# Scores of the last key block interleaved with the projection of q and k in a self-attention kernel

## What was changed

The key blocks' groups become (2), (1 and 3), (0) instead of (2 and 3), (1), (0). In the tensor program the first half of the projection moves from ahead of the first half of v to behind the scores of block 1, and in it each of the first four projection matmuls is followed by two of block 3's score matmuls on the other half of the rows. The signal for the second group's exponential moves into the projection. The exponentials are 512, 1024 and 1024 wide instead of 768, 768 and 1024, and GpSimd masks block 3 with the second group.

```diff
--- before.py
+++ after.py
@@ -89,10 +89,10 @@
         CONSTS = 16 * 2
 
 
-        AT, STEP = (0, 1024, 1792, 1792 + 256), (512, 384, 384, 384)
-
-
-        GROUPS = (((2, 0), (3, 256)), ((1, 0),), ((0, 0),))
+        AT, STEP = (0, 1024, 2048, 1024 + 384), (512, 512, 256, 512)
+
+
+        GROUPS = (((2, 0),), ((1, 0), (3, 384)), ((0, 0),))
 
         FILLS = (((3, 0),), ((2, 0),), ((1, 0), (0, 256)))
 
@@ -139,25 +139,29 @@
 
             def scores(v, g):
 
-                par = v % 3
                 if g == 0:
                     pe.wait_ge(ql_out, v + 1)
                     pe.wait_ge(kl_out, v + 1)
                 if v or g:
                     pe.wait_ge(exp_out, 3 * v + g)
                 for j, at in GROUPS[g]:
-                    ks, n = slice(j * T, (j + 1) * T), S - j * T
-                    for c, (k, q) in enumerate(((k_hi, q_hi), (k_hi, q_lo), (k_lo, q_hi))):
-                        for h in (0, 1):
-                            mm(st[:, h, at:at + n], k[HALF[h], par, ks], q[HALF[h], par, j * T:S],
-                               start=(c == 0), stop=False)
-                    if (j, at) == GROUPS[g][0]:
-                        for i in NEEDS[g]:
-                            pe.wait_ge(rows_in[i][v % 2], rows_of(v))
-                    for h in (0, 1):
-                        last = mm(st[:, h, at:at + n], ones_r[HALF[h], :], shift[HALF[h], v % 2, j * T:S],
-                                  start=False, stop=True)
-                last.then_inc(st_done, 1)
+                    if (g, j) == (1, 3) and has(v + 2):
+                        break
+                    for h, c in ((h, c) for c in range(4) for h in (0, 1)):
+                        if (h, c) == (0, 3) and (j, at) == GROUPS[g][0]:
+                            for i in NEEDS[g]:
+                                pe.wait_ge(rows_in[i][v % 2], rows_of(v))
+                        last = score(v, j, at, h, c)
+                if g != 1 or not has(v + 2):
+                    last.then_inc(st_done, 1)
+
+            def score(v, j, at, h, c):
+
+                par, ks, n = v % 3, slice(j * T, (j + 1) * T), S - j * T
+                if c == 3:
+                    return mm(st[:, h, at:at + n], ones_r[HALF[h], :], shift[HALF[h], v % 2, j * T:S], start=False, stop=True)
+                k, q = ((k_hi, q_hi), (k_hi, q_lo), (k_lo, q_hi))[c]
+                return mm(st[:, h, at:at + n], k[HALF[h], par, ks], q[HALF[h], par, j * T:S], start=(c == 0), stop=False)
 
             def sums(v):
                 pe.wait_ge(added, 4 * v + 4)
@@ -214,6 +218,7 @@
                         pe.wait_ge(kl_out, v)
                 else:
                     pe.wait_ge(qk_part, 2 * v + 2)
+                mixed = part == 0 and has(v - 2)
                 for c, (w, x) in enumerate(((w_hi, x_hi), (w_hi, x_lo), (w_lo, x_hi))):
                     for h in (0, 1):
                         qk = (h + part) % 2
@@ -223,6 +228,12 @@
                             last.then_inc(qk_part, 1)
                         if part == 1 and c == 2:
                             last.then_inc((q_done, k_done)[qk], 1)
+                        if mixed and c < 2:
+                            j, at = GROUPS[1][1]
+                            for n in (2 * c, 2 * c + 1):
+                                last = score(v - 2, j, at, 1 - h, n)
+                            if (c, h) == (1, 1):
+                                last.then_inc(st_done, 1)
 
             def bias():
 
@@ -243,8 +254,6 @@
                     scores(u, 0)
                 if has(u + 1):
                     maxima(u + 1, 0)
-                if has(u + 2):
-                    project(u + 2, 0)
                 if u == LAST - 1:
                     bias()
                     context_keys()
@@ -252,6 +261,8 @@
                     values(u + 1, 0)
                 if has(u):
                     scores(u, 1)
+                if has(u + 2):
+                    project(u + 2, 0)
                 if u == -2:
                     project(u + 2, 1)
                 if has(u + 1):
@@ -468,19 +479,20 @@
 
                 p, acc = probs[:, u % 2, :], p_sum[:, u % 2, :, :]
                 heads = lambda j, lo, hi: p[:, AT[j]:AT[j] + 2 * STEP[j]].rearrange(
-                    "p (h s) -> p h s", h=2)[:, :, lo:hi] if j < 3 else p[:, AT[2]:AT[2] + 2 * STEP[2]].rearrange(
-                    "p (h s) -> p h s", h=2)[:, :, 256 + lo:256 + hi]
+                    "p (h s) -> p h s", h=2)[:, :, lo:hi] if j < 3 else p[:, AT[1]:AT[1] + 2 * STEP[1]].rearrange(
+                    "p (h s) -> p h s", h=2)[:, :, 384 + lo:384 + hi]
                 pool.wait_ge(exp_out, 3 * u + part + 1)
                 if part == 0:
-                    causal(heads(2, 0, T), [[0, 2]])
-                    causal(heads(3, 0, T), [[0, 2]]).then_inc(masked, 1)
+                    causal(heads(2, 0, T), [[0, 2]]).then_inc(masked, 1)
                     return
                 if part == 1:
+                    causal(heads(3, 0, T), [[0, 2]])
                     causal(heads(1, 0, T), [[0, 2]]).then_inc(masked, 1)
                     pool.wait_ge(masked, 3 * u + 1)
                     if u >= 2:
                         pool.wait_ge(sum_done, u - 1)
                     nc.gpsimd.tensor_tensor(acc[:, :, T:], heads(1, T, 3 * T), heads(2, 0, 2 * T), ALU.add).then_inc(added, 1)
+                    pool.wait_ge(masked, 3 * u + 2)
                     pool.wait_ge(added, 4 * u + 1)
                     nc.gpsimd.tensor_tensor(acc[:, :, 2 * T:], acc[:, :, 2 * T:], heads(3, 0, T), ALU.add).then_inc(added, 1)
                     return
```

## What the kernel has to compute

```python
q = jnp.einsum('bse,hed->bhsd', x, Wq) + bq[None, :, None, :]
k = jnp.einsum('bse,hed->bhsd', x, Wk) + bk[None, :, None, :]
v = jnp.einsum('bse,hed->bhsd', x, Wv) + bv[None, :, None, :]
scores = jnp.einsum('bhsd,bhtd->bhst', q, k) / jnp.sqrt(jnp.float32(DH))
scores = jnp.where(causal[None, None, :, :], scores, -jnp.inf)
attn = jax.nn.softmax(scores, axis=-1)
out = jnp.einsum('bhst,bhtd->bhsd', attn, v)
...
return out @ Wo + bo
```

## Baseline

| what | value |
|---|---|
| median of 3 runs | 421.7 us (421.54 to 421.75) |
| the profiled execution, time | 420.25 us |
| the profiled execution, span | 418.5 us |
| busy PE / PEld / DVE / ACT / POOL | 383.1 / 276.6 / 307.4 / 237.4 / 239.7 us |
| mean granted TensorE clock | 0.976 |
| chain that ended last, share of PE / DVE / ACT | 77% / 11% / 6% |

### One profiled run, no edit

One profiled execution on the slowest core, in us unless ns is written; L12 is line 12 of the kernel. 1 busy time (PEld: TensorE's weight loads), 2 busy tenths in 40 slices (PEclk: granted clock), 3 DMA queues, 4 the chain that ended last, 5 costly groups with the idle time before them and its releaser, 6 DMA issues.

```text
span 418.5 us, 9900 instructions
## 1 busy us (share of the span) xinstructions
PE 383.1 (92%) x3698; PEld 276.6 (66%) x3698; DVE 307.4 (73%) x924; ACT 237.4 (57%) x352; POOL 239.7 (57%) x338
## 2 busy tenths in 40 slices
PE   3789999999999999999999999799999999998821
PEld 1587677776777767777677777667876865544410
DVE  0667888778887788887887788784536636789896
ACT  2356655566566665576655665464321356787941
POOL 3368785566655666666656667375825422132775
PEclk9989999999999999999999999899999999999985
DMA  7112011010103100000000000000000000000001
GB/s 254 22 8 53 3 17 27 4 8 5 5 4 80 26 1 3 2 4 3 1 2 2 2 3 2 0 2 3 3 0 2 2 2 0 2 2 2 25 27 52
DMA packets 41568, 6.96 MB, mean 17 GB/s; under 512 B 38320, under 2 KB 40240, under 8 KB 41392
## 3 DMA queue, kind: packets, MB, share of 16 engines
q1 hardware_dynamic: 41520, 6.32, 9.4%
HBM read 5.12 MB, written 1.05 MB: 15 GB/s over the span
## 4 chain that ended last, share of the span: by engine, by line
PE 77%; DVE 11%; ACT 6%; issue 3%; DMA 1%; SPq 0%; POOLq 0%; POOL 0%; DVEq 0%; ACTq 0%
PE banks L178 14%; PE banks L152 14%; PE banks L220 10%; PE banks L704 7%; PE banks L197 5%; PE banks L136 4%; PE banks L158 4%; PE banks L171 4%; PE banks L748 3%; PE banks L761 3%; PE banks L169 2%; PE banks L727 2%; ACT probs L292 1%; DVE unused L358 1%; PE banks L684 1%
## 5 line engine op out<-in xcount | busy, mean ns | idle before, releaser
L292 ACT ACTIVATE probs<-banks 128x768 f32<-128x768 f32 (+1 forms) x96 | 84.9, 885 | 106.4 <-PE banks L158 106.4
L358 DVE CUSTOM_DVE_ANT_0 unused<-banks,neg_mask 128x512 bf16<-128x512 f32 (+3 forms) x256 | 112.6, 487 | 27.6 <-PE banks L136 26.2
L457 POOL TENSOR_SCALAR_AFFINE_SELECT probs<-probs 128x256 f32<-128x256 f32 x128 | 51.1, 412 | 104.7 <-ACT probs L292 101.4
L178 PE MATMUL banks<-probs,v_nat 128*64 128x256 f32 (+3 forms) x512 | 74.5, 433 | 0.0
L178 PEld LDWEIGHTS banks<-probs,v_nat 128*64 128x64 f32 x512 | 36.6, 137 | 45.3 <-issue 40.4
L903 POOL TENSOR_TENSOR rstd<-var_e,halves 128x4 f32<-128x4 f32 (+1 forms) x16 | 14.4, 898 | 60.1 <-DVE var_e L979 59.8
L152 PE MATMUL banks<-q_hi,k_hi 64*128 64x256 f32 (+3 forms) x256 | 44.1, 336 | 1.6 <-ACT probs L292 1.6
L367 DVE SCALAR_TENSOR_TENSOR q_lo<-banks,bias_qk,q_hi 128x512 fp32r<-128x512 f32 x32 | 24.0, 751 | 28.4 <-ACT q_hi L311 28.4
L158 PE MATMUL banks<-shift,ones_r 64*128 64x256 f32 (+3 forms) x256 | 41.9, 320 | 1.5 <-DMA shift<-neg_max 1.5
L152 PE MATMUL banks<-q_lo,k_hi 64*128 64x256 f32 (+3 forms) x256 | 42.2, 322 | 0.0
L152 PE MATMUL banks<-q_hi,k_lo 64*128 64x256 f32 (+3 forms) x256 | 42.1, 321 | 0.0
(11 more groups left out here) (125 smaller groups left out, 833.9 us busy)
## 6 DMA issues: line engine op xcount, KB each, us to landing
shift<-neg_max SPq DMA_DIRECT2D x256, 0.5 KB, 2.0
attn_t<-w_qkv SPq DMA_DIRECT2D x1, 1344.0 KB, 7.2
attn_t<-xT SPq DMA_DIRECT2D x4, 256.0 KB, 7.4
x_s<-x_nat SPq DMA_DIRECT2D x1, 1024.0 KB, 5.0
wo_s<-wo SPq DMA_DIRECT2D x1, 512.0 KB, 4.2
out<-y_out SPq DMA_DIRECT2D x2, 256.0 KB, 2.8
out<-y_out SPq DMA_DIRECT2D x4, 128.0 KB, 1.7
neg_mask<-causal SPq DMA_DIRECT2D x1, 256.0 KB, 4.0
```

What stands on the lines that cost most here:

```text
L178: last = mm(o_ps[HALF[h], j * T:S], v_nat[:, v // 2 % 2, j, v % 2, HALF[h]], p_of(v, j, h, 0, S - j * T), start=(j == 0), stop=(j == NT - 1))
L292: nc.scalar.activation(probs[:, v % 2, AT[j]:AT[j] + 2 * n].rearrange("p (h s) -> p h s", h=2), st[:, :, 0:n], ACT.Exp, scale=D ** -0.5).t ...
L358: last = V.tensor_tensor_reduce(out=unused[:, h, at:at + n], in0=mx[:, h, at:at + n], in1=neg_mask[:, S - n:S], scale=-1.0, scalar=3.0e38, ...
L457: return nc.gpsimd.affine_select(out=blk, in_=blk, compare_op=ALU.is_ge, fill=0.0, base=0, pattern=pattern + [[1, T]], channel_multiplier=-1)
```

## On the chip

The edit cost 5.0% of the run time.

The change made the kernel slower: 442.8 us (441.7 to 445.0) against 421.7 us (421.5 to 422.7) of the kernel before on the same chip, ratio 1.050 (95% interval 1.046 to 1.055). The profiled execution after has a span of 440.7 us.

What follows compares the result with a forecast made beforehand. The prediction took TensorE, running without a gap, to bound the steady slots at 8.63 us. A longer loop through v's wait would add 25 x 0.49 = 12 us plus about 0.5, giving 434 us, range 427 to 439.

Steps and rivals of the forecast that it cites:

- 8.13: Steady slot before the change: loop from the start of v's first half to the next attn_t write's end, in us.
- a wait of v that doesn't die out: First half of v, reached at 193.22, waits about half a microsecond for the attn_t write, recurring because it closes a loop.
- the loop's sum with the interleaved projection inside it: Loop from v to the next attn_t write: 9.03 to 9.21 us, 0.40 to 0.58 a slot more.
- The interleaved piece: First half of the projection mixed with block 3's scores on opposite row halves: 0.9 to 1.08 us instead of 1.08.
- The upper bound of 1.08: Projection half and block 3's scores without overlap: 0.69 us plus 0.39 us.
- 25 pay in full: Of some 28 attention slots with the wait, 25 counted at 0.49 us each, 12 us.
- about 0.5 us to all the rest: Added to the 12 us; a few slots that also split x were already longer.
- TensorE's gain: Interleaving in the steady slots saves at most about 0.2 us of TensorE time a slot, lost in v's wait.
- the faster outcome that the prediction allowed for: VectorE reaches the attn_t write earlier, v doesn't wait, 30 slots keep 0.2 us each: 415.7 us; faster by over 0.2%: 0.10.

## Afterwards

### Why the direction was right and the size too small

**The main cause.** Moving the first half of the projection of q and k behind the first half of v is what made the kernel slower. v writes the PSUM banks that VectorE reads to write attn_t, the normalised attention, so it waits for that write. The write in turn depends on the projection that follows v: through q_hi (the high part of q) on ScalarE, ScalarE's series from there to r_near (a first reciprocal of the sums), and VectorE's last three operations. With the projection behind v this loop is longer than TensorE's own work, and TensorE waited for attn_t in 28 slots; a slot (one step of the pipeline over pairs of heads) went from 8.61 to 9.37 us. The prediction named this loop and this wait, and the runs bear it out:

| what differs from the kernel before | time | steady slot |
|---|---|---|
| nothing | 421 to 422 us | 8.61 us |
| groups of key blocks alone | 428.0 us | 8.76 us |
| projection moved behind v alone | 435.2 us | 9.13 us |
| both, no interleave | 443.4 us | 9.35 us |
| both, interleaved (the change) | 442.8 us | 9.37 us |
| the change, with one VectorE operation of 0.73 us ahead of attn_t left out (the product of the sums and r_near) | 433.5 us | 9.00 us |
| the kernel before, with the same operation left out | 417.1 us | 8.61 us |

The move alone adds 0.52 us a slot to the kernel before and 0.59 to the regrouped one, of the 0.76 in all. Of the 0.52 the loop by itself accounts for 0.31 (8.13 + 0.69 + 0.10 = 8.92 us); the rest comes from block 1's scores, which in that kernel wait for the first exponential as well. With the new groups and the projection behind v, interleaved or not, they don't, and the wait for attn_t is the last. The last two rows show that the loop runs through VectorE: one operation less there shortens the slot of the changed kernel by 0.37 us and that of the kernel before not at all.

The Trainium skill, in "Trainium Kernel Development and Optimization", Best Practices, says that consistent bubbles can mean that SBUF or PSUM ran out. The trace fits: the kernel uses all eight PSUM banks, v shares two of them with the normalisation, and TensorE's bubble before v is 0.48 us in the steady slot shown. No run gave v banks of its own.

**Direction: right.** The prediction said slower, by a wait of v that doesn't die out, and so it was. One part of its path was not: it led the loop from q_lo through VectorE's program order, but the first of VectorE's three last operations waits 0.15 us for r_near, which comes at the end of ScalarE's series. The two ways are within about 0.1 us of each other, so the sum didn't suffer from it.

**Size: 12 us forecast, 21 measured.** The step that failed is the loop's sum with the interleaved projection inside it, put at 8.13 + 0.90 to 1.08 = 9.03 to 9.21 us; it is 9.36 to 9.37. The 8.13, which takes in 0.05 us from the end of the attn_t write to the start of v, held within 0.02. Two terms were too small.

- *The interleaved piece.* The prediction gave it 0.90 to 1.08 us, on the idea that the 128-column scores of block 3, the last key block, on one half of the rows hide behind the projection's 512-column matmuls on the other. It takes 199.58 - 198.43 = 1.15 us, and 1.15 us in a row without interleave. Nothing is hidden. A pair of projection matmuls takes 0.23 us, 0.115 each, and a pair of 128-column scores 0.11 to 0.12, up to 0.06 each; six of the one and eight of the other make 0.69 + 0.46 = 1.15 us in either order. The upper bound of 1.08 came from 0.39 us for block 3, read from its first matmul to the start of the next group, and missed that the 512-column pair behind it then takes 0.29 us instead of 0.23.
- *The restart after a wait.* The first pair of v takes 197.50 - 197.28 = 0.22 us after the wait, where the same pair took 0.12 before. The prediction had no term for it. It adds 0.1 us.

With both, 8.13 + 1.15 + 0.1 = 9.38 us, against 9.36 to 9.37 measured. The count of slots was nearly right: the prediction let 25 pay in full, and 24 did, with 0.76 us instead of 0.49, which makes 18.2 us. It gave about 0.5 us to all the rest; the three slots that also split x paid 0.9 and the gap near the end of the stage 1.5.

**What the prediction said of TensorE's gain** (at most 0.2 us a slot, lost in the wait) was also off, as there was no gain to lose. From the 9.36 us take the wait of 0.65 us, from where v is reached (196.40 + 0.23) to its start at 197.28, and the 0.1 of the restart: 8.61 us of work, as before. For this reason the faster outcome that the prediction allowed for, 415.7 us if v didn't wait, was out of reach by the interleave.

**What my expectations of the runs missed** is one thing: a slot holds more than one loop. The exponential of the first group is hidden by what TensorE does before the second group. With the projection taken from that stretch, the scores of block 1, in the second group, can come to wait for it. They do with the projection moved alone, which is why that cost 14 us and not 8, and in the changed kernel with one VectorE operation less, which is why that gave back 9 us and not 16.

### What to carry to other kernels

When an engine runs gapless, look at a reorder's loops and not at its work: for each wait that the moved piece now stands behind, add up the chain from that wait back to itself with the piece inside, and compare it with the engine's own work per iteration; do this for every wait in the iteration, as the next-longest loop takes over when the first is cut. Price an interleave of short matmuls from the trace by start-to-start spacing over the whole stretch, the first longer matmul behind it included, and count on no overlap until a run shows it.

### What the hardware showed that I had not expected

Short matmuls on opposite halves of the rows gain less here than long ones do. A pair of 512-column matmuls takes 0.23 us, against 0.11 to 0.12 for a pair of 128 columns: a quarter of the columns, half the time. A pair of 256 columns takes 0.12 us too (194.42 - 194.30), so from 256 columns to 128 a pair hardly gets shorter. Each matmul has a weight load of its own here, and no run tells which of the two sets that time. Putting the short ones between long ones on the other half left the stretch at 1.15 us. The Trainium skill ("TensorE: Matmul & The Clock Gate", Back-to-back issue gap) gives about 56 ns for a single warm 128-column matmul and about 216 ns for 512 columns; by those figures the trace shows the two halves of a 512-column pair overlapping and the two of a 128-column pair spaced as if one followed the other.

After a wait TensorE restarted about 0.1 us late in these runs, and the weight load was then not ahead of its matmul. The weight load of v in the changed kernel starts with its matmul, at 197.28:

```profile
197.28 0.19 PEld L201 LDWEIGHTS banks<-w_hi,x_hi 64*128 64x128 f32 x2 [0.80 <-DVE attn_t L416]
```

In the kernel before it starts at 194.07, 0.23 us ahead of its matmul at 194.30:

```profile
194.07 0.19 PEld L197 LDWEIGHTS banks<-w_hi,x_hi 64*128 64x128 f32 x2
```

The same page of the Trainium skill (Step-by-step: what each phase is for) says that TensorE pulls weight loads ahead of matmuls in flight. The trace agrees where nothing waits; behind the wait on a semaphore the load was not pulled ahead, and in the slot shown that cost 0.1 us on top of the wait.
